# Relative terms of three head pairs per matmul, with large stores, a ring of four remainders, and ACT sharing the middle parts

### What does this kernel compute?

```python
attn = einsum('bqd,bkd->bqk', q * SCALE, k)          # 12 heads, 2304 x 2304 each
r_q = q.reshape(b * NH, h, w, HD)
rel_h = einsum('bhwc,hkc->bhwk', r_q, Rh)             # Rh[h, k] = rel_pos_h[h - k + 47]
rel_w = einsum('bhwc,wkc->bhwk', r_q, Rw)             # Rw[w, k] = rel_pos_w[w - k + 47]
attn = attn.reshape(b * NH, h, w, h, w) + rel_h[:, :, :, :, None] + rel_w[:, :, :, None, :]
out = einsum('bqk,bkd->bqd', softmax(attn.reshape(b * NH, hw, hw)), v)
```

### What was edited?

In `relative`, one matmul takes the queries of the three pairs of heads of an image at once (144 moving columns, same weights), so there are 192 matmuls in place of 576. The groups are now image 0 columns, image 0 rows, image 1 columns, image 1 rows, with 6 blocks of 8 positions each. ACT first copies a block out of PSUM as f32 into a new SBUF tile `terms` (1152 elements a partition), and high part and remainder are made from there, a pair of heads at a time (384 elements, 72 units as before). The ring of remainders grows from two to four. Of the middle parts ACT copies one in three, DVE the others. The parts of a group of three pairs are stored once all of it is done (columns) or after each half (rows), 6 DMAs each time, into a plain layout [head, part, 48, L]. `relative_attention` reads the same rows from that layout, with one load more for the score tiles (10, was 9) and ten more for the attend tiles (17, was 7) of each unit.

```diff
@@ -1995,67 +1995,78 @@
     HEADS = 128 // D3
-    N = B * NH3 // HEADS
+    NP = NH3 // HEADS
+    ROWS = 8
+    NBLK = H // ROWS
+    GROUPS = [(b, s) for b in range(B) for s in (1, 0)]
+    HALVES = 2
+    RESTS = 4
+    N = len(GROUPS) * NBLK * NP
     with Phase(nc, "re") as ph:
         rel = ph.sb("rel", [128, 2, 2 * H - 1, HEADS])
-        qs = ph.sb("qs", [128, 2, L])
-        p = [[ph.sb(f"p{a}{r}", [HEADS * H, 2, L], BF16) for a in range(3)] for r in range(2)]
-        rest = ph.sb("rest", [HEADS * H, 2, 8, H])
-        ps = [ph.psum(f"ps{r}", [HEADS * H, 8, H]) for r in range(2)]
-        s_rel, s_mm, s_p0, s_rest, s_p1, s_p2 = (ph.sem(n) for n in "rel matmul part0 rest part1 part2".split())
-        s_q = [ph.sem(f"q{r}") for r in range(2)]
+        qs = ph.sb("qs", [128, B, NP, L])
+        p = [[ph.sb(f"p{a}{r}", [HEADS * H, NP, L], BF16) for a in range(3)] for r in range(2)]
+        rest = ph.sb("rest", [HEADS * H, RESTS, ROWS, H])
+        ps = ph.psum("ps", [HEADS * H, 2, ROWS, 256])
+        terms = ph.sb("terms", [HEADS * H, 2, ROWS, NP * H])
+        s_rel, s_mm, s_terms, s_p0, s_rest, s_p1_act, s_p1_dve, s_p2 = (
+            ph.sem(n) for n in "rel matmul terms part0 rest part1act part1dve part2".split())
+        s_q = [ph.sem(f"q{b}") for b in range(B)]
         s_out = [ph.sem(f"out{r}") for r in range(2)]
-        NC = 12
-        STORES = 3 * HEADS * (NBX + 2)
+        W_STORES, H_STORES = 3 * HEADS, 3 * HEADS * HALVES
         def by_column(ap):
             return ap.rearrange("p (r b y x) -> p b x r y", b=NBX, y=BY, x=BX)
-        def at(r, a, m):
-            if m < NC // 2:
-                return rows_first(p[r][a][:, 0, m * BROW:(m + 1) * BROW])
-            c = m - NC // 2
-            return by_column(p[r][a][:, 1, :])[:, c // 2, 8 * (c % 2):8 * (c % 2) + 8]
-        def of(ap, m):
-            return ap.rearrange("p k (b x) -> p k b x", b=NBX) if m < NC // 2 else \
-                ap.rearrange("p k (r y) -> p k r y", y=BY)
+        def unit(n):
+            g = n % NP
+            blk = n // NP % NBLK
+            group = n // NP // NBLK
+            return group, GROUPS[group][1], blk, g
+        def at(a, n):
+            group, s, blk, g = unit(n)
+            ap = p[group % 2][a][:, g, :]
+            if s == 0:
+                return rows_first(ap[:, blk * BROW:(blk + 1) * BROW])
+            return by_column(ap)[:, blk // 2, ROWS * (blk % 2):ROWS * (blk % 2) + ROWS]
+        def of(ap, n):
+            return ap.rearrange("p k (r y) -> p k r y", y=BY) if unit(n)[1] else \
+                ap.rearrange("p k (b x) -> p k b x", b=NBX)
+        def terms_of(n):
+            group, s, blk, g = unit(n)
+            return of(terms[:, n // NP % 2, :, g * H:(g + 1) * H], n)
         with nc.Block() as block:
             @block.sync
             def _(sp):
                 sp.dma_start(rel[:, :, :, :], relw).then_inc(s_rel, 16)
-                q_v = q.rearrange("(h p) n -> h p n", p=128)
-                for r in range(2):
-                    sp.dma_start(qs[:, r, :], q_v[r]).then_inc(s_q[r], 16)
-                for h in range(N):
-                    r = h % 2
-                    if h + 2 < N:
-                        sp.wait_ge(s_mm, NC * (h + 1))
-                        sp.dma_start(qs[:, r, :], q_v[h + 2]).then_inc(s_q[r], 16)
-                    for s in range(2):
-                        sp.wait_ge(s_p2, NC * h + NC // 2 * (s + 1))
+                q_v = q.rearrange("(b g p) n -> b p g n", b=B, p=128)
+                for b in range(B):
+                    sp.dma_start(qs[:, b, :, :], q_v[b]).then_inc(s_q[b], 16)
+                for group, (b, s) in enumerate(GROUPS):
+                    r = group % 2
+                    base = NBLK * NP * group
+                    dst = rel_h if s == 0 else rel_w
+                    pieces = HALVES if s == 0 else 1
+                    for i in range(pieces):
+                        sp.wait_ge(s_p2, base + NBLK * NP * (i + 1) // pieces)
+                        part = slice(i * L // pieces, (i + 1) * L // pieces)
                         for a in range(3):
-                            for g in range(HEADS):
-                                head = HEADS * h + g
-                                rows = p[r][a][g::HEADS, s, :]
-                                if s == 0:
-                                    n = HALF * BY
-                                    for half in range(2):
-                                        sp.dma_start(rel_h[head, half, n * a:n * (a + 1), :],
-                                                     rows[n * half:n * (half + 1), :]).then_inc(s_out[r], 16)
-                                else:
-                                    for bx in range(NBX):
-                                        sp.dma_start(rel_w[head, bx, BX * a:BX * (a + 1), :],
-                                                     rows[BX * bx:BX * (bx + 1), :]).then_inc(s_out[r], 16)
-                for r in range(2):
-                    sp.wait_ge(s_out[r], 16 * STORES * (N // 2))
+                            for e in range(HEADS):
+                                sp.dma_start(dst[NH3 * b + e:NH3 * (b + 1):HEADS, a, :, part].rearrange("g y n -> y g n"),
+                                             p[r][a][e::HEADS, :, part]).then_inc(s_out[r], 16)
+                sp.wait_ge(s_out[0], 16 * B * W_STORES)
+                sp.wait_ge(s_out[1], 16 * B * H_STORES)
             @block.tensor
             def _(pe):
@@ -2065,63 +2076,83 @@
                     return rel[:, s, H - 1 - pos:2 * H - 1 - pos, :].rearrange("p c g -> p (c g)")
-                for h in range(N):
-                    r = h % 2
-                    pe.wait_ge(s_q[r], 16 * (h // 2) + 16)
-                    for m in range(NC):
-                        s, n = m // (NC // 2), NC * h + m
-                        if n >= 2:
-                            pe.wait_ge(s_rest, n - 1)
-                        for k in range(8):
-                            pos = 8 * (m % (NC // 2)) + k
-                            at_q = rows_first(qs[:, r, m * BROW:(m + 1) * BROW])[:, k] if s == 0 else \
-                                by_column(qs[:, r, :])[:, pos // BX, pos % BX]
-                            last = pe.matmul(of(ps[m % 2][:, :, :], m)[:, k], table(s, pos), at_q,
+                for group, (b, s) in enumerate(GROUPS):
+                    if s == 1:
+                        pe.wait_ge(s_q[b], 16)
+                    for blk in range(NBLK):
+                        i = NBLK * group + blk
+                        if i >= 2:
+                            pe.wait_ge(s_terms, i - 1)
+                        for k in range(ROWS):
+                            pos = ROWS * blk + k
+                            if s == 0:
+                                at_q = qs[:, b, :, blk * BROW:(blk + 1) * BROW]\
+                                    .rearrange("p g (b y x) -> p y g b x", b=NBX, y=BY)[:, k]
+                            else:
+                                at_q = qs[:, b, :, :].rearrange("p g (r b y x) -> p b x g r y", b=NBX, y=BY, x=BX)[:, pos // BX, pos % BX]
+                            last = pe.matmul(ps[:, i % 2, k, 0:NP * H], table(s, pos), at_q,
                                              start=True, stop=True, skip_group_check=True)
                         last.then_inc(s_mm, 1)
             @block.scalar
             def _(act):
-                for h in range(N):
-                    r = h % 2
-                    if h >= 2:
-                        act.wait_ge(s_out[r], 16 * STORES * (h // 2))
-                    for m in range(NC):
-                        act.wait_ge(s_mm, NC * h + m + 1)
-                        act.activation(at(r, 0, m), of(ps[m % 2][:, :, :], m), ACT.Copy).then_inc(s_p0, 1)
+                def evict(i):
+                    act.wait_ge(s_mm, i + 1)
+                    if i >= 2:
+                        act.wait_ge(s_rest, NP * (i - 1))
+                    act.activation(terms[:, i % 2, :, :], ps[:, i % 2, :, 0:NP * H], ACT.Copy).then_inc(s_terms, 1)
+                def high(n):
+                    group, s, blk, g = unit(n)
+                    if n % (NP * NBLK) == 0 and group >= 2:
+                        act.wait_ge(s_out[group % 2], 16 * (H_STORES if group % 2 else W_STORES) * (group // 2))
+                    act.wait_ge(s_terms, n // NP + 1)
+                    act.activation(at(0, n), terms_of(n), ACT.Copy).then_inc(s_p0, 1)
+                evict(0)
+                for i in range(N // NP):
+                    high(NP * i)
+                    if i + 1 < N // NP:
+                        evict(i + 1)
+                    for g in range(1, NP):
+                        high(NP * i + g)
+                    n = NP * i
+                    act.wait_ge(s_rest, n + 1)
+                    act.activation(at(1, n), of(rest[:, n % RESTS, :, :], n), ACT.Copy).then_inc(s_p1_act, 1)
             @block.vector
             def _(dve):
```

(51 more changed lines are left out.)

### Where does the old version spend its time?

One profiled execution on the slowest core, in us unless ns is written; L12 is line 12 of the kernel. 1 busy time (PEld: TensorE's weight loads), 2 busy tenths in 40 slices (PEclk: granted clock), 3 DMA queues, 4 the chain that ended last, 5 costly groups with the idle time before them and its releaser, 6 DMA issues. The chain is left out here.

```text
span 9086.0 us, 123723 instructions
## 1 busy us (share of the span) xinstructions
PE 7685.3 (85%) x39516; PEld 3486.3 (38%) x39516; DVE 6697.8 (74%) x13755; ACT 4417.3 (49%) x9006; POOL 1598.2 (18%) x1410
## 2 busy tenths in 40 slices
PE   4955777776787799999999999988786999999994
PEld 2522333333445133333333333334465444444432
DVE  3868999999345688898888898856633666666662
ACT  0264333333223688888888888832232232323230
POOL 0004777776222000000000000004332000000000
PEclk9967999999887699999999999998875999999996
DMA  4136666665235111011111011021344334343425
GB/s 170 47 156 191 193 195 196 192 193 177 99 136 180 34 32 32 17 32 32 32 32 32 17 32 32 18 88 64 136 155 117 73 77 88 74 92 70 95 41 188
DMA packets 405568, 875.86 MB, mean 96 GB/s; under 512 B 139111, under 2 KB 243039, under 8 KB 379938
## 3 DMA queue, kind: packets, MB, share of 16 engines
q1 hardware_dynamic: 399810, 861.65, 33.1%
q10 hardware_dynamic: 5184, 7.08, 0.2%
HBM read 637.04 MB, written 231.49 MB: 96 GB/s over the span
## 5 line engine op out<-in xcount | busy, mean ns | idle before, releaser
L2503 DVE TENSOR_REDUCE at_nmax<-at_ps 128x1 f32<-128x464 f32 (+1 forms) x2160 | 1371.6, 635 | 315.4 <-PE at_ps L2327 305.7
L2432 ACT ACTIVATE at_junk<-at_ps,at_nmax 128x464 bf16<-128x464 f32 (+1 forms) x2160 | 1394.7, 646 | 361.3 <-DVE at_nmax L2503 332.6
L2477 DVE SCALAR_TENSOR_TENSOR at_w<-at_ps,at_e 128x464 f32<-128x464 f32 (+1 forms) x2160 | 1353.1, 628 | 22.3 <-PE at_ps L2327 21.6
L2428 ACT ACTIVATE at_e<-at_ps 128x464 f32<-128x464 f32 (+1 forms) x2160 | 1182.3, 548 | 119.0 <-PE at_ps L2327 116.1
L2861 ACT ACTIVATE at_w<-at_ps 128x768 f32<-128x768 f32 x648 | 525.6, 811 | 1341.2 <-PE at_ps L2790 1341.1
L793 POOL TENSOR_TENSOR ss_read<-ss_state,ss_cb 128x768 f32<-128x768 f32 x576 | 1043.1, 1811 | 145.8 <-DVE ss_state L920 109.6
L2898 DVE TENSOR_REDUCE at_nmax<-at_ps 128x1 f32<-128x384 f32 x1296 | 683.1, 554 | 397.1 <-PE at_ps L2764 339.4
L865 ACT ACTIVATE ss_ps<-ss_dt,ss_a_rate 128x768 f32<-128x768 f32 x576 | 521.3, 905 | 916.6 <-DVE ss_state L920 911.8
L2327 PE MATMUL at_ps<-at_ka,at_qa 96*128 96x464 bf16 (+1 forms) x2160 | 806.9, 374 | 98.4 <-ACT at_junk L2432 57.1
L828 PE MATMUL ss_ps<-ss_read,ss_idn 128*128 128x512 f32 (+1 forms) x2304 | 840.4, 489 | 34.3 <-POOL ss_read L793 34.3
L2327 PE MATMUL at_ps<-at_qa,at_ka 99*128 99x464 bf16 (+1 forms) x2160 | 786.9, 364 | 50.5 <-ACT at_e L2428 42.0
(11 more groups left out here) (247 smaller groups left out, 11196.1 us busy)
## 6 DMA issues: line engine op xcount, KB each, us to landing
ss_cb<-c_rows SPq DMA_DIRECT2D x1152, 192.0 KB, 3.4
split<-qk_p SPq DMA_DIRECT2D x72, 576.0 KB, 6.4
plain<-qk_y SPq DMA_DIRECT2D x24, 1152.0 KB, 4.2
at_rel<-rel_h SPq DMA_DIRECT2D x108, 216.0 KB
at_xs<-split SPq DMA_DIRECT2D x36, 576.0 KB
at_xs<-split SPq DMA_DIRECT2D x36, 432.0 KB
at_rel<-rel_w SPq DMA_DIRECT2D x72, 216.0 KB
u<-ci_ut SPq DMA_DIRECT2D x12, 1152.0 KB
```

The lines of the kernel that those rows point to most:

```text
L2428: act.activation(e[:, (NC * (tb + k) + c) % EB, 0:chunks[c][1]], bank(SCORE_B, tb + k, c), ACT.Exp).then_inc(s_keys_exped, 1)
L2432: act.activation(junk[:, (NC * (ta + k) + c) % NA, 0:chunks[c][1]], bank(SCORE_A, ta + k, c), ACT.Exp, bias=nmax[:, ta + k, c:c + 1], accu ...
L2477: dve.scalar_tensor_tensor(w[:, t % WB, part(c)], bank(GATE, t, c), 1.0, e[:, (NC * t + c) % EB, 0:chunks[c][1]], ALU.mult, ALU.mult, accu ...
L2503: dve.tensor_reduce(nmax[:, ta + k, c:c + 1], bank(SCORE_A, ta + k, c), AX.X, ALU.max, negate=True).then_inc(s_max_taken, 1)
```

### How fast was the old version?

| | |
|---|---|
| measured, median of 3 | 9105.05 us (9088.91 to 9105.87) |
| profiled execution | 9087.81 us, span 9086.0 us |
| whole span | PE 85% busy, DVE 74%, ACT 49%, POOL 18% |
| 6705 to 6830 us (`relative`, first half) | PE 101.68, DVE 45.60, ACT 42.19, POOL 47.39 us busy of 125; granted clock 0.50; 98 GB/s |
| 6830 to 6950 us (`relative`, second half) | PE 91.81, DVE 47.16, ACT 41.23, POOL 51.87 us busy of 120; granted clock 0.50; 86 GB/s |
| 6960 to 8900 us (`relative_attention`, start of the last projection) | PE 1834.82, DVE 1264.19, ACT 548.54 us busy of 1940; granted clock 0.98; DMA share 0.42, 84 GB/s |

### What did the forecast say?

In `relative`, ACT was to bound the columns and PE the rows: 17 (start) + 103 (columns) + 53 (rows) + 4 (first fill) + 14 (tail) = 191 us, 61 less, with the attention's added issues vanishing; 9043 us, range 9015 to 9070.

### Did it help?

The kernel now needs 0.87% less time.

The changed kernel takes 9013.78 us (median of 4; 9010.59 to 9026.17), the kernel before 9096.98 us (median of 4; 9080.54 to 9105.87). The ratio is 0.9913, with a 95% interval of 0.99 to 0.9925, or about 79 us less. The profiled execution took 9026.17 us, span 9024.3 us.

What follows compares the result with a forecast made beforehand.

Steps and rivals of the forecast that it cites:

- The stage that computes the relative terms: `relative`, first load to first instruction of the attention: 252 us before, forecast 191 us, 61 less.
- PE sets the pace in most of it: Stage before: 44 PE records in 7.25 us, 190 us for 1152, no other engine busy half of the time.
- ACT as the limit of the columns, 8.6 us a block: Column blocks after: one eviction and four copies on ACT, 8.6 us each, 103 us for twelve.
- PE as the limit of the rows, 4.4 us a block: Row blocks after: 16 PE records at about 0.275 us, 4.4 us each, 53 us for twelve.
- had DVE at less than POOL: Blocks after: POOL's three subtractions 5.5 us in columns and 2.7 in rows, DVE less.
- The 5.5 us said for POOL's three column subtractions: Column blocks after: POOL's three subtractions take 5.5 us, below ACT's 8.6 us.
- Start of the stage, from the load of the queries to the first matmul, 17 us: Before the first matmul, queries of three pairs must land instead of one: 5.4 us become about 17.
- Tail, from POOL's last instruction to the attention's first, left at 13.7 us: Behind the last unit, 6 large stores replace 18 small ones; bytes replace issues, so 13.7 us stays.
- The attention, whose loads became more and finer, unmoved: Attention: ten or eleven added issues a unit should vanish in the queue's 32 us of idle time a unit.
- 6 had been said: Attention: ten or eleven added issues of a unit, at some 0.5 us, cost the queue 6 us.
- The danger named, loads that land late at every unit: Attention: finer loads hold up PE 3 us or more in 36 units, giving 9150 us; chance of slower 0.05.

### Why the prediction had the direction right and the gain too small

The prediction was 9043 us, 62 us less than before, with a range of 9015 to 9070; measured were 79 us less by the ratio. Taken off the 9105.05 us from which the prediction started, that is 9026 us; the measured median, 9013.78 us, lies 1 us below the range. The stage that computes the relative terms (from the load of its queries to the first instruction of the attention, in profiled executions) was to shrink by 61 us and shrank by 76.3, from 252.2 to 175.8 us.

**The main cause.** Two limits took turns in that stage, and the change lifts both: PE's pace with narrow matmuls, and the ring of two buffers in which DVE hands its remainders to POOL. With one matmul of 48 columns for each pair of heads put back, the stage takes 38.8 us longer: each of the 1152 records (two to a matmul) then costs 0.160 us at 1.2 GHz, 7.68 us a block of 8 positions and three pairs, where the merged ones let a row block pass in 4.09 us. With the ring put back to two it takes 30.8 us longer. The ring of four alone, in the kernel before, saves 32.2 us of the stage and 0.31% of the kernel, and then leaves PE busy 188.3 of 193 us. Counted in the order ring, rest (the f32 tile, ACT's share, loads and stores), merged matmul, the 76.3 us are 32.2, 5.3 and 38.8. The shares lean on each other: with DVE copying all the middle parts (the second of each value's three bf16 parts), of which ACT copies a third in the change, the stage takes 15.1 us longer, and most of its column blocks take 8.9 us, more than the 7.68 that narrow matmuls need. No run takes the f32 tile alone away.

**"PE sets the pace in most of it": half of the story.** Right for the rows, where the 16 records of a pair's tile take 2.56 us and all others wait. Wrong for the columns: a tile took 3.8 us there, with PE waiting 1 us of it (29.9 us in all), the serial sum of a DVE subtraction, a DVE copy and a POOL subtraction, closed by the ring of two. The prediction never named the ring as a limit, and did not have to for its sum, since it priced the blocks after by what each engine would need. That is why its time came near without its cause being complete.

**What a narrow record's price consists of: the weights, most likely.** The same 96 weight columns with 48 moving columns cost 0.160 us a record, and 144 moving columns cost 0.26 us at the same clock (4.16 us for 16 records): three times the columns for 1.6 times the time. With 48 columns moving, the weight loads kept PEld busy for 183.96 of 184 us. The Trainium skill says in "TensorE: Matmul & The Clock Gate", section "LDWEIGHTS (loading the stationary operand)", that the time of a weight load goes with its columns and not with the depth; no run here changed the columns or the depth of the weights, so that they and not a fixed cost of a record set the price is not shown.

**ACT as the limit of the columns, 8.6 us a block: the term that was mis-sized.** It measured 7.55 us, 12.6 us less over 12 blocks. The durations of ACT's copies (1.8 to 2.2 us) were added up, but a copy starts before the record of the last one ends: two of them take 3.58 us together, and with the eviction a block has five in 7.55 us. ACT has no gap to speak of there, busy 37.08 of the 37.48 us from 6740.44 on, but it is not the limit alone: with only one of eight rows evicted the stage stays at 176.1 us.

**PE as the limit of the rows, 4.4 us a block: wrong, 4.09 us.** PE waits there for ACT to empty its PSUM tile, and its clock is not held at 0.50 any more. It was close: at 0.50 the 16 records of a block took 4.16 us. Busy time of the changed kernel over 53 us, most of them rows (PE, PEld, DVE, ACT, POOL, then granted clock, DMA share, GB/s):

```profile
6787.00:6840.00 53.00, 37.89 (x156) 30.91 (x155) 46.65 (x47) 47.70 (x46) 41.73 (x28) 0.76 0.47 146
```

What bounds the rows is POOL and DVE in turn: POOL's three subtractions and the DVE copies and subtractions that cannot run beside them. Giving DVE the third copy as well raised the row block from 4.09 to 4.37 us and the stage by 15.1 us. The prediction summed each engine alone and had DVE at less than POOL. Over the stage DVE is busy 140.9 us (subtractions 72.8, copies 68.1) and POOL 114.8. A part of that comes from the new f32 tile: the kernel before, given only the ring of four, takes its subtractions from PSUM, and they cost 50.4 us, none over 0.88 us; read from the tile in SBUF they cost 72.8, and up to 2.15 us each. (The 5.5 us said for POOL's three column subtractions do not follow from the row cited, whose extremes are 0.91 and 2.37 us; the timeline before has 1.83 each, which gives them.) The Trainium skill's page "SBUF — State Buffer", section "Who interferes with whom", says that DVE and GpSimd share a pair of ports as an exclusive lock, which goes to the one that issues first. It says that a DVE copy in a two-port mode contends for it, and that a DVE instruction with two SBUF inputs contends with a GpSimd instruction that reads SBUF. The trace agrees on the copy: 0.35 us while POOL is idle, 1.06 us when it starts 0.3 us into POOL's subtraction, and it ends 0.2 us behind it. It agrees on the subtractions too: one alone takes 0.54 us, two in a row of which the second starts within POOL's take 1.73, and POOL's takes 1.16 us in place of 0.91 when it starts 0.15 us into DVE's.

**Start of the stage, from the load of the queries to the first matmul, 17 us: 11.1 us.** The load of three pairs was priced as three times the old one, 5.4 us. But the DMAs moved 328 GB/s in those 5.4 us, about 1.76 MB, of which the pair is 1.18; the rest did not triple. The two pairs that came on top are 2.36 MB. At the 376 GB/s of the 11.1 us after they take 6.3 us, and 5.4 + 6.3 = 11.7 us, near what was measured.

**Tail, from POOL's last instruction to the attention's first, left at 13.7 us: 9.55 us.** Issuing 6 stores in place of 18 does count. With the stores cut into three the tail is 14.5 us and the stage 5.7 us longer.

**The attention, whose loads became more and finer, unmoved: right.** The added loads cost the queue 4.7 us a unit (6 had been said), out of 32 us of idle time, and the attention takes 1891.4 us against 1890.6. The danger named, loads that land late at every unit, did not come.

The misses all go one way: columns 12.6 us, rows 3.7, start 5.9, tail 4.2. That is 26 us, and the stage was overestimated by only 15 (191 against 175.8). That it came so near is in part luck; the rest was taken back by what the sum left out: the last block needs 11.0 us from its eviction to POOL's last instruction, where one row block of 4.4 had been counted, and at each of the two changes from columns to rows one block takes 6.9 us in place of 4.4.

### What carries over to other kernels?

Before pricing a stage by its busiest engine, follow one item round the ring of buffers: with two places, the steps of a producer and a consumer that hand work to each other add up instead of overlapping, and two more places were worth 32 us here. A matmul that moves few columns past many weight columns is dear per column: here 48 columns past 96 cost 0.160 us a record and 144 cost 0.26, so widening the moving side paid. But the gain ends where the next chain starts: the ring alone brought 32 us of the 76, and everything but the ring 45.5. Work of DVE and POOL in SBUF that collided here (copies, and subtractions once both inputs lay in SBUF) is to be summed, not laid side by side. One copy a block moved to ACT then brought 1.35 us in the columns, where a copy alone takes 1.0, and 0.28 us in the rows, where it takes 0.35.

### What did the runs show of the hardware?

- An f32 matmul of 96 weight columns by 48 moving columns costs 0.160 us a record at 1.2 GHz, two records each, and by 144 columns 0.26 us. At 2.4 GHz 16 of the wide records took 2.20 us, 0.14 each (with all middle parts on DVE).
- A DVE copy of 96x384 f32 to bf16 takes 0.35 us beside an idle POOL and 1.06 us when it starts within a POOL subtraction of the rows; in the columns it takes 1.0 and up to 2.66 us. It ends behind POOL, by 0.2 us in the rows and 0.85 in the columns.
- A DVE subtraction of 96x384 f32 from PSUM never took more than 0.88 us beside POOL's work; with both inputs in SBUF it took up to 2.15 us.
- Making the bf16 parts in column order costs ACT 1.8 us in place of 0.49 for the same 384 elements, and POOL, which also reads one of them so, 1.83 in place of 0.91.
- With PE all but continuously busy on narrow records (183.93 of 184 us) the granted clock stayed at 0.50. With wide records and the ring of two it was 0.69, though PE was busy only 93.69 of 167 us.
- Behind the last POOL instruction eighteen stores cost 14.5 us, six stores of the same bytes 9.55.
